# Layer 0's feed-forwards: expert outputs added to the residual times their weight

**Trace summary.** How to read it: one execution, slowest core, us unless ns; L and a number is a source line. 1 busy time by engine, 2 the same in 40 slices (tenths; PEclk the granted TensorE clock), 3 DMA queues, 4 the chain that set the end, 5 groups by cost and what they waited for, 6 DMA issues and landing times. The chain is left out here.

```text
span 894.3 us, 11525 instructions; the slowest of 8 cores (879.2 to 894.3 us)
## 1 busy us (share of the span) xinstructions
PE 728.4 (81%) x3947; PEld 404.1 (45%) x3947; DVE 584.4 (65%) x1247; ACT 495.8 (55%) x751; POOL 368.2 (41%) x272
## 2 busy tenths in 40 slices
PE   3656689998777889988887579976998899999757
PEld 1312334432333574546473222324766566666445
DVE  5657889999656454225545199968665966665374
ACT  3775156678432634574643189964882354465446
POOL 3900579999511014301003107915105256556350
PEclk9859899999887999999797799996997999999869
DMA  5482385250002330000228786002000000000000
GB/s 135 152 127 34 93 175 128 43 114 8 1 0 90 119 95 0 1 1 1 95 95 283 171 235 134 7 7 81 1 0 1 1 2 1 1 2 1 1 1 12
DMA packets 34532, 54.80 MB, mean 61 GB/s; under 512 B 6745, under 2 KB 23771, under 8 KB 33582
## 3 DMA queue, kind: packets, MB, share of 16 engines
q1 hardware_dynamic: 33409, 53.23, 23.4%
q10 hardware_dynamic: 1064, 0.84, 0.3%
HBM read 45.20 MB, written 7.80 MB: 59 GB/s over the span
## 5 line engine op out<-in xcount | busy, mean ns | idle before, releaser
L1416 POOL TENSOR_TENSOR l0aa_e<-l0aa_e,l0aa_et 128x1024 f32<-128x1024 f32 (+1 forms) x53 | 112.4, 2153 | 18.7 <-DMA l0aa_et<-l0a_table 13.8
L2578 POOL TENSOR_TENSOR l1b_total<-l1b_total,l1b_e 128x448 f32<-128x448 f32 (+6 forms) x105 | 73.9, 734 | 55.5 <-ACT l1b_e L2724 55.1
L3265 ACT ACTIVATE l1aa_e<-l1aa_e 128x1536 f32<-128x1536 f32 x48 | 71.2, 1484 | 17.0 <-DVE l1aa_e L3295 12.9
L1236 DVE TENSOR_REDUCE l0a_low<-l0aa_pP 128x8 f32<-128x1024 f32 x62 | 73.4, 1218 | 9.8 <-PE l0aa_pP L1230 8.9
L128 POOL TENSOR_TENSOR ahead_ln_rstd<-ahead_ln_var_eps,minus_half 128x4 f32<-128x4 f32 x6 | 7.6, 1271 | 168.4 <-DVE ahead_ln_var_eps L77 168.4
L1550 ACT ACTIVATE l0aa_e<-l0aa_pS 128x512 f32<-128x512 f32 x108 | 60.7, 593 | 23.7 <-PE l0aa_pS L1457 14.8
L2724 ACT ACTIVATE l1b_e<-l1b_bank 128x512 f32<-128x512 f32 x56 | 33.1, 593 | 40.8 <-DVE l1b_bank L2636 40.5
L3297 DVE SCALAR_TENSOR_TENSOR l1aa_e<-l1aa_pS,l1a_ceiling 128x1536 f32<-128x1536 f32 x32 | 53.6, 1752 | 0.0
L1457 PE MATMUL l0aa_pS<-l0a_qs,l0a_ks 128*128 128x512 bf16 (+2 forms) x192 | 47.2, 332 | 7.3 <-ACT l0aa_e L1550 3.6
L1223 PE MATMUL l0aa_pP<-l0a_ks,l0a_qs 128*128 128x512 bf16 (+3 forms) x166 | 40.6, 351 | 11.7 <-DVE l0a_low L1236 5.9
L3227 PE MATMUL l1aa_pS<-l1a_qs,l1a_ks 128*128 128x512 bf16 (+3 forms) x192 | 39.4, 328 | 11.9 <-DVE l1aa_e L3295 6.4
(11 more groups left out here) (533 smaller groups left out, 1853.5 us busy)
## 6 DMA issues: line engine op xcount, KB each, us to landing
f_wB<-l0f_weights SPq DMA_DIRECT2D x16, 512.0 KB, 7.0
l0aa_et<-l0a_table SPq DMA_DIRECT2D x4, 1536.0 KB, 9.9
l1b_near_q<-n_L_attn_b_near_by_query SPq DMA_DIRECT2D x1, 3072.0 KB, 13.9
l0aa_et<-l0a_table SPq DMA_DIRECT2D x4, 512.0 KB, 11.5
l_w<-in_L_ffn_w SPq DMA_DIRECT2D x2, 1024.0 KB, 8.6
l0a_qs<-l0a_qd SPq DMA_DIRECT2D x4, 384.0 KB
l0a_ks<-l0a_kd SPq DMA_DIRECT2D x4, 384.0 KB
l1a_ceiling<-in_causal_ceiling SPq DMA_DIRECT2D x1, 1536.0 KB, 11.7
```

The lines of the kernel that those rows point to most:

```text
L1236: return nc.vector.tensor_reduce(low, bank.rearrange("p (u t) -> p u t", t=P), AX.X, ALU.min)
L1416: nc.gpsimd.tensor_tensor(es, es, t, ALU.mult).then_inc(multiplied, heads)
L2578: nc.gpsimd.tensor_tensor(rows, rows, e[:, s - 2, at:at + LOCAL - kb * HALF], ALU.add).then_inc(added, 1)
L3265: nc.scalar.activation(es, es, ACT.Exp, scale=1 / ROOT).then_inc(e_done, 1)
```

**Starting point.**

| | before |
|---|---|
| median of 3 runs | 895.6 us (895.07 to 920.76) |
| the profiled execution's own time | 896.09 us |
| its span on the profiled core, the slowest | 894.3 us |
| spans of the 8 cores | 879.2 to 894.3 us |
| granted TensorE clock of the profiled core | 0.918 of full speed |
| PE busy | 728.4 us (81%) |
| DVE busy | 584.4 us (65%) |
| ACT busy | 495.8 us (55%) |
| POOL busy | 368.2 us (41%) |
| the first feed-forward | 281.5 to 330.9 us of the span |
| the second ends at | 468.5 us of the span |
| granted clock, 280 to 300, 300 to 327 us | 0.74, 0.94 |

**Reference program.**

```python
def _L0_ffn_ref(x, gate_w, lb_bias, w1, w2, cfc, cproj):
    logits = jnp.einsum('btd,ed->bte', x, gate_w)
    _, idx = jax.lax.top_k(logits + lb_bias, K)
    sel_logits = jnp.take_along_axis(logits, idx, axis=-1)
    w = jax.nn.sigmoid(sel_logits)
    w = w / (jnp.sum(w, axis=-1, keepdims=True) + 1e-06)
    ...
    we = jnp.einsum('nke,nk->ne', onehot, wf)
    hidden = jnp.square(jax.nn.relu(jnp.einsum('nd,ehd->neh', xf, w1)))
    expert_out = jnp.einsum('neh,edh->ned', hidden, w2)
    moe_out = jnp.einsum('ned,ne->nd', expert_out, we).reshape(Bx, Tx, Dx)
    sh = jnp.square(jax.nn.relu(jnp.einsum('btd,hd->bth', x, cfc)))
    shared = jnp.einsum('bth,dh->btd', sh, cproj)
    return moe_out + shared
...
x = x + _L0_ffn_ref(_layernorm(x, axis=-1), L0_ffn_gate_w, ...)
x = x + _L0_attn_b_ref(_layernorm(x, axis=-1), ...)
x = x + _L0_ffn_ref(_layernorm(x, axis=-1), L0_ffn_gate_w, ...)
```

**Change tried.** A down's result is no longer summed in PSUM. Each expert's output goes to one of three banks, with tokens on the partitions, and DVE adds it to `x` block by block, times the token's weight, which is then a number per partition. The weights stay in `we` as the gate wrote them: their transposes, copies, the store and the broadcast loads go. The banks for the ups become three instead of four, and the downs run on another schedule (`downs_due`).

```diff
--- before.py
+++ after.py
@@ -510,13 +510,23 @@
             turn_back(groups - 1)
 
 
-def l0_ffn(nc, x, C, tag, we_dram, ahead=None):
+def l0_ffn(nc, x, C, tag, ahead=None):
 
 
     E = 8
     HT = E + 1
-    RING, HIDDEN, LAG = 4, 10, 7
+    RING, HIDDEN, SUMS = 3, 10, 3
     N = GROUPS * HT
+    PER_GROUP = E * GROUP_BLOCKS + 1
+
+    def downs_due(n):
+
+        return max(0, n - 5) + max(0, n - 8) // 2
+
+    def summed(n):
+
+        return n // HT * PER_GROUP + n % HT * GROUP_BLOCKS
+
     with ExitStack() as ctx:
         def sb(name, shape, dt=F32):
             return ctx.enter_context(nc.sbuf_tensor(f"{tag}_{name}", shape, dt))
@@ -532,23 +542,18 @@
         A = ln_ahead(sem)
         xt = sb("xt", [P, GROUPS, GROUP])
         rT = sb("rT", [P, HIDDEN, GROUP])
-        hT = sb("hT", [P, RING, GROUP])
         G8 = [P, GROUP_BLOCKS, E]
-        lg, sc, eq, sel1, sel2, sg, we = (sb(n, G8) for n in ("lg", "sc", "eq", "sel1", "sel2", "sg", "we"))
+        lg, sc, eq, sel1, sel2, sg = (sb(n, G8) for n in ("lg", "sc", "eq", "sel1", "sel2", "sg"))
+        we = sb("we", [P, GROUPS, GROUP_BLOCKS, E])
         mx, den = sb("mx", [P, GROUP_BLOCKS]), sb("den", [P, GROUP_BLOCKS])
-        weT = sb("weT", [E, 2, GROUP])
-        wB = sb("wB", [P, 2, E, GROUP])
         pH = [pb(f"pH{i}", [P, GROUP]) for i in range(RING)]
-        pY = [pb(f"pY{i}", [P, GROUP]) for i in range(2)]
+        pY = [pb(f"pY{i}", [P, GROUP]) for i in range(SUMS)]
         pT, pG = pb("pT", [P, GROUP]), pb("pG", [P, GROUP])
 
         ln_step, ln_ve, ln_rough = sem("ln_step"), sem("ln_ve"), sem("ln_rough")
         xn_ready, xT_done, xt_ready, lg_done = sem("xn_ready"), sem("xT_done"), sem("xt_ready"), sem("lg_done")
         g_step, lg_ready, sg_ready = sem("g_step"), sem("lg_ready"), sem("sg_ready")
-        we_done, weT_ready, wb_used = sem("we_done"), sem("weT_ready"), sem("wb_used")
-        we_out = [sem("we_out0"), sem("we_out1")]
-        we_in = [[sem(f"we_in{par}_experts{e}") for e in range(0, E, 2)] for par in (0, 1)]
-        h_done, r_ready, s_ready, hT_used, x_done = (sem(n) for n in ("h_done", "r_ready", "s_ready", "hT_used", "x_done"))
+        h_done, r_ready, s_ready, y_done, x_summed = (sem(n) for n in ("h_done", "r_ready", "s_ready", "y_done", "x_summed"))
         G_STEPS = 18
 
         block = ctx.enter_context(nc.Block())
@@ -557,13 +562,6 @@
         def _(sp):
             if ahead is not None:
                 ahead(sp)
-            for g in range(GROUPS):
-                par = g % 2
-                sp.wait_ge(weT_ready, g + 1)
-                sp.dma_start(we_dram[par], weT[:, par, :]).then_inc(we_out[par], 16)
-                sp.wait_ge(we_out[par], 16 * (g // 2 + 1))
-                for e in range(0, E, 2):
-                    sp.dma_start(wB[:, par, e:e + 2], we_dram[par:par + 1, e:e + 2].broadcast_to([P, 2, GROUP])).then_inc(we_in[par][e // 2], 16)
 
         @block.gpsimd
         def _(pool):
@@ -620,26 +618,27 @@
                 steps.done(nc.vector.tensor_reduce(den[:], sg[:], AX.X, ALU.add))
                 steps.done(nc.vector.tensor_scalar(den[:], den[:], 1e-6, None, ALU.add))
                 steps.done(nc.vector.reciprocal(mx[:], den[:]))
-                if gn:
-                    dve.wait_ge(we_done, gn)
-                steps.done(nc.vector.tensor_tensor(we[:], sg[:], bcast(mx[:], E), ALU.mult))
+                steps.done(nc.vector.tensor_tensor(we[:, gn], sg[:], bcast(mx[:], E), ALU.mult))
                 steps.close()
 
-            def weigh(g, e):
+            def add_expert(g, e):
 
                 n = g * HT + e
-                dve.wait_ge(s_ready, n + 1)
-                if e % 2 == 0:
-                    dve.wait_ge(we_in[g % 2][e // 2], 16 * (g // 2 + 1))
-                if n >= RING:
-                    dve.wait_ge(hT_used, n - RING + 1)
-                nc.vector.tensor_tensor(hT[:, n % RING, :], rT[:, n % HIDDEN, :], wB[:, g % 2, e, :], ALU.mult).then_inc(wb_used, 1)
-
-            def finish(g):
-
-                dve.wait_ge(hT_used, (g + 1) * HT)
+                dve.wait_ge(y_done, n + 1)
+                for k in range(GROUP_BLOCKS):
+                    xs = x[:, (g + 1) * GROUP_BLOCKS + k, :]
+                    if e:
+                        dve.wait_ge(x_summed, summed(n - 1) + k + 1)
+                    nc.vector.scalar_tensor_tensor(xs, pY[n % SUMS][:, k * P:(k + 1) * P], we[:, g, k, e:e + 1], xs,
+                                                   ALU.mult, ALU.add).then_inc(x_summed, 1)
+
+            def add_shared(g):
+
+                n = g * HT + E
+                dve.wait_ge(y_done, n + 1)
+                dve.wait_ge(x_summed, summed(n))
                 xs = x[:, (g + 1) * GROUP_BLOCKS:(g + 2) * GROUP_BLOCKS, :]
-                nc.vector.tensor_tensor(xs, xs, pY[g % 2][:].rearrange("p (k d) -> p k d", d=DIM), ALU.add).then_inc(x_done, 1)
+                nc.vector.tensor_tensor(xs, xs, pY[n % SUMS][:].rearrange("p (k d) -> p k d", d=DIM), ALU.add).then_inc(x_summed, 1)
 
             ln_steps, gs = Steps(dve, ln_step, LN_STEPS, 0), [Steps(dve, g_step, G_STEPS, gn) for gn in (0, 1)]
             ln_first(ln_steps, 1)
@@ -649,21 +648,20 @@
             ln_second(ln_steps, 1)
             for g in range(GROUPS):
                 for e in range(E):
-                    weigh(g, e)
+                    add_expert(g, e)
                     if g == 0 and e == 1:
                         gate_first(gs[1], 1)
                     if g == 0 and e == 2:
                         gate_second(gs[1])
                     if g == 0 and e == 3:
                         gate_weights(gs[1], 1)
-                    if g and e == 2:
-                        finish(g - 1)
+                    if g == 1 and e == 2:
+                        ln_ahead_first(nc, dve, x, C, A)
                     if g == 1 and e == 4:
-                        dve.wait_ge(x_done, 1)
-                        ln_ahead_first(nc, dve, x, C, A)
-                    if g == 1 and e == 6:
                         ln_ahead_second(nc, dve, x, C, A)
-            finish(GROUPS - 1)
+                add_shared(g)
+                if g == 0:
+                    dve.wait_ge(x_summed, PER_GROUP)
 
         @block.scalar
         def _(act):
@@ -675,18 +673,10 @@
                 act.wait_ge(lg_ready, gn + 1)
                 nc.scalar.activation(sg[:], lg[:], ACT.Sigmoid).then_inc(sg_ready, 1)
 
-            def to_weT(gn):
-                act.wait_ge(we_done, gn + 1)
-                nc.scalar.activation(weT[:, gn % 2, :], pT[0:E, :], ACT.Copy).then_inc(weT_ready, 1)
-
             def relu(n):
                 act.wait_ge(h_done, n + 1)
                 if n >= HIDDEN:
-                    g, f = (n - HIDDEN) // HT, (n - HIDDEN) % HT
-                    if f < E:
-                        act.wait_ge(wb_used, g * E + f + 1)
-                    else:
-                        act.wait_ge(hT_used, (g + 1) * HT)
+                    act.wait_ge(y_done, n - HIDDEN + 1)
                 nc.scalar.activation(rT[:, n % HIDDEN, :], pH[n % RING][:], ACT.Relu).then_inc(r_ready, 1)
 
             def square(n):
@@ -696,13 +686,9 @@
             to_xt(0)
             for n in range(N):
                 relu(n)
-                if n == 11:
-                    to_weT(1)
                 square(n)
                 if n == 0:
                     gate_sigmoid(0)
-                if n == 2:
-                    to_weT(0)
                 if n == 5:
                     to_xt(1)
                 if n == 7:
@@ -714,7 +700,7 @@
 
                 if gn:
                     pe.wait_ge(xn_ready, gn)
-                    pe.wait_ge(weT_ready, gn)
+                    pe.wait_ge(xt_ready, gn)
                 for k in range(GROUP_BLOCKS):
                     ins = nc.tensor.transpose(pT[:, k * P:(k + 1) * P], xn[gn][:, k, :], C["ident"][:])
                 ins.then_inc(xT_done, 1)
@@ -729,14 +715,6 @@
                                            start=True, stop=True)
                 ins.then_inc(lg_done, 1)
 
-            def weights_T(gn):
-
-                pe.wait_ge(g_step, (gn + 1) * G_STEPS)
-                pe.wait_ge(xt_ready, gn + 1)
-                for k in range(GROUP_BLOCKS):
-                    ins = nc.tensor.transpose(pT[0:E, k * P:(k + 1) * P], we[:, k, :], C["ident"][:])
-                ins.then_inc(we_done, 1)
-
             def up(n):
 
                 if n >= RING:
@@ -745,33 +723,26 @@
 
             def down(n):
 
-                g, f = n // HT, n % HT
-                if f < E:
-                    pe.wait_ge(wb_used, g * E + f + 1)
-                else:
-                    pe.wait_ge(s_ready, (g + 1) * HT)
-                hidden = hT[:, n % RING, :] if f < E else rT[:, n % HIDDEN, :]
+                pe.wait_ge(s_ready, n + 1)
+                if n >= SUMS:
+                    pe.wait_ge(x_summed, summed(n - SUMS + 1))
                 for k in range(GROUP_BLOCKS):
```

(21 more changed lines are left out.)

**Estimate beforehand.** The prediction took the weights' trip to hold back the downs in both layer-0 feed-forwards, with PE setting the pace from there. Gains of 6.4 and 6 us, together about 12.5 us, gave 883 us, between 877 and 890.

**Effect.** Run time went down by 1.6%.

The changed kernel takes 884.3 us (median of 4 runs, 883.14 to 886.43) against 897.1 us for the kernel before in the same comparison: a ratio of 0.9839, with a 95% interval of 0.9801 to 0.9877, so about 1.6% faster. The profiled execution has a span of 883.1 us on its slowest core, against 894.3 us.

What follows compares the result with a forecast made beforehand.

Steps and rivals of the forecast that it cites:

- the sum: Layer-0 feed-forwards: adds PE's 18 downs and 11 ups, about 27 us, and DVE's work; last addition at about 324.5.
- The first down, 6.7 us earlier: First layer-0 feed-forward: the first matmul down moves from about 301.2 to about 294.5 us.
- 1.1 us for an expert's four multiply-adds: DVE in both feed-forwards: four 128x128 multiply-adds take 1.1 us, 17.6 us a stage against 10.5 us before.
- the way to a slower kernel, 0.48 us each: DVE becomes the limit: 0.48 us instead of 0.28 each, 13 us more a stage, kernel about 908 us; slower 0.05.
- The end of a stage, 6.4 and 6 us earlier: Both feed-forwards: the first's last addition moves from 330.9 to about 324.5 us, 6.4 us; the second gains 6 us.
- The kernel's time, 883 us: Whole kernel: both stages together save about 12.5 us, giving 883 us, between 877 and 890.
- Nothing behind them waits for a fixed time, so it carries to the end: Behind the two feed-forwards: their whole gain, about 12.5 us, reaches the kernel's end.

**Why the prediction was right.**

**The main cause.** The weights, stored in DRAM and read back broadcast to all partitions (the trip), held back the first matmul down of each feed-forward, and the change removes that wait. In the kernel before, the first token group's weights were ready at 291.1 us, yet DVE waited 7.32 us in the first stage and 6.53 us in the second for them to come back from DRAM. With nothing but the wait dropped from the kernel before, the two stages fell from 47.6 and 46.0 us to 42.7 and 42.0 us, as means over the cores, which is 8.8 of the 9.8 us that the change took off them. The kernel took 890.5 us, a gain of 1.0% where the change gained 1.6%. With the trip and its wait put back into the changed kernel, it took 896.3 us, as long as before (ratio 0.9987, 0.9963 to 1.001). The trip's work without the wait cost 0.9 us in the first stage of the changed kernel and 1.8 us in the second, and the wait on top of it another 4.0 and 1.2 us.

The slowest core of the kernel before shows the store (`l0f_weights`, 16 KB), the loads that wait for it (`f_wB`, 512 KB each), the first down and the second:

```profile
292.77 0.30 SPq L563 DMA_DIRECT2D l0f_weights<-f_weT  x1
294.24 2.41 SPq L566 DMA_DIRECT2D f_wB<-l0f_weights  x4
...
301.15 2.08 PE L755 MATMUL f_pY<-l_w,f_hT 128*128 128x128 f32 x8 [3.38 <-DVE f_hT L636]
...
304.52 1.05 PE L755 MATMUL f_pY<-l_w,f_hT 128*128 128x128 f32 x8
```

The loads were issued 1.47 us after the store, and DVE began at 300.41 us, 6.17 us behind the first load's issue and 7.64 us behind the store's. The Trainium skill, "DMA: Bandwidth & Descriptors", section "Anatomy of one DMA — SWDGE (gpsimd) path", puts the fixed cost of one DMA that GpSimd issues at about 2.0 us, most of it the receipt of the written data. A store and loads that wait for it would pay that twice, an estimate of 4 us from that page before any data has moved. The DMAs here are issued by SP and not by GpSimd, and the store was done in less than that figure, within 1.47 us; the measured 7.64 us are what counts.

**What the wait cost besides its length: not in the sum.** When PE began the first down after standing still for 3.38 us, its clock was low. That down took 2.08 us where the next took 1.05 us, and the two matmuls up between them 1.67 us instead of 1.02 us, 1.7 us more in all. The windows of the same core show length, busy times of PE, PEld, DVE, ACT and POOL, then PE's granted clock, 0.59 right behind the wait, the DMA share and GB/s:

```profile
301.00:305.00 4.00, 3.85 (x15) 3.02 (x16) 3.59 (x16) 0.50 (x2) 0.00 (x0) 0.59 0.56 229
305.00:310.00 5.00, 5.00 (x31) 3.42 (x29) 4.40 (x12) 3.43 (x7) 0.00 (x0) 1.00 0.01 3
```

From the first down to the end of the first stage PE was granted 0.90 to 0.95 of its clock on the cores of the kernel before, and 1.00 on all of the changed kernel. The prediction had the clock at nothing. The first stage in its two parts, as means over the cores, in us:

| | to the first down | from there to the end | the stage |
|---|---|---|---|
| before | 18.4 | 29.2 | 47.6 |
| before, the wait dropped | 15.9 | 26.8 | 42.7 |
| changed | 12.7 | 29.6 | 42.3 |
| changed, one addition for each expert | 13.0 | 27.9 | 40.9 |

Dropping the wait shortens both parts. The changed kernel reaches its first down another 3.2 us earlier and takes 2.8 us longer from there, in part because the second group's gate logits now come behind the first down and in part because of DVE's multiply-adds (1.7 us less with one addition for each expert). So the new place of the weights and the new order of the downs together bring 0.4 us beyond the dropped wait in this stage, and 0.6 us in the second.

**The first down, 6.7 us earlier: right.** The sum set it 13.0 us into the stage, and it came 12.9 us into it (19.6 before), on the slowest core of each profile. On the mean core it came 5.7 us earlier (18.4 and 12.7 us).

**1.1 us for an expert's four multiply-adds: right.** They took 1.12 us alone and 1.06 us in a row (sixteen in 4.23 us), 17.4 us a stage. The estimate came from four other instructions of 128x128 with scalars per token; reading PSUM and waiting on a semaphore that was already set added nothing. That is why the way to a slower kernel, 0.48 us each, did not come about.

**The end of a stage, 6.4 and 6 us earlier: right on the slowest core, in part by luck.** There it was 6.9 and 5.8 us. The sum filled DVE, from its first multiply-add on, with 28.5 us of work without a pause, and the stage did end 28.5 us behind it. But DVE was busy for only 24.9 us of them and waited for PE for 2.6 us: work that was put too high and waits that were left out cancelled. For PE the sum said 27 us from the first down on, where its own 29 matmul groups of 0.88 us make 25.5; PE was busy for 27.3 us. PE and DVE did end close together (40.9 and 42.5 us into the stage), as the sum had them, and with DVE's four multiply-adds exchanged for one addition, a stage got only 1.4 or 1.1 us shorter. The mean core gained less, 5.3 and 4.5 us, because the kernel before had first stages of 46.2 to 49.8 us on different cores. After the change the first stage took 42.5 us on seven cores.

**The kernel's time, 883 us: 884.3 us measured, closer than its terms.** The forecast took the gain of one slow core, 12.5 us, off 895.6 us. On the mean core the two stages and the attention between them gained 8.9 us and the whole span 10.2 us (889.5 to 879.3 us), of which 1.3 us came in stages that the change does not touch. The medians were 12.8 us apart, as the kernel before took 897.1 us in that comparison.

**The order of the downs: no term of its own in the sum, and it mattered.** The sum used the earlier first down, but it priced PE and DVE by their totals, as if they could always be kept busy together. With the downs in the old order the changed kernel's first stage took 45.4 us instead of 42.3 us on the cores that kept their clock, since DVE, with 1.1 us for an expert, was left idle early and fell behind at the end. The new order (the first down an up earlier, and two downs behind every second up from the eleventh on) is what lets the sum by totals hold. Without it the first stage would have kept 2.2 of its 5.3 us.

**"Nothing behind them waits for a fixed time, so it carries to the end": missed by 0.9 us.** The attention between the feed-forwards took 91.1 us on every core but one (91.2), against 90.2 us. The windows of the kernel before (core 2), from the first down to the stage's end and then the start of the attention, with the columns as above:

```profile
301.00:330.90 29.90, 27.41 (x168) 21.38 (x168) 17.36 (x55) 12.87 (x22) 1.39 (x1) 0.94 0.32 102
331.80:334.10 2.30, 2.29 (x20) 2.30 (x21) 1.42 (x10) 0.23 (x1) 1.70 (x4) 1.00 0.03 7
```

The same view of the changed kernel, core 4, from just behind the first down to the start of the attention, and the start of the attention:

```profile
294.00:323.20 29.20, 26.04 (x166) 20.05 (x165) 24.70 (x103) 15.18 (x27) 1.04 (x2) 1.00 0.00 1
323.20:327.20 4.00, 3.99 (x21) 4.00 (x22) 2.65 (x17) 0.32 (x1) 2.00 (x4) 0.58 0.02 4
```

And the attention's first matmuls in the timelines, before (core 2):

```profile
331.81 2.02 PE L1103 MATMUL l0b_pA<-l0b_wf,l0b_wqkT 128*128 128x128 f32 x16 [1.67 <-PEq L54]
```

and after (core 4):

```profile
323.21 3.63 PE L1074 MATMUL l0b_pA<-l0b_wf,l0b_wqkT 128*128 128x128 f32 x16 [2.44 <-PEq L54]
```

The granted clock was 1.00, the full 2.4 GHz, at the start of the attention before, and 0.58 after, that is mostly the lower level of 1.2 GHz, and the same sixteen matmuls took 3.63 us instead of 2.02 us. What PE did ahead of them differs: in the changed kernel it stood still for 2.44 us while DVE finished the last experts, against 1.67 us; with one addition for each expert it stood still for 2.01 us, the matmuls took 2.02 us and the attention 90.1 us. So DVE's multiply-adds cost 1.0 us in the attention behind the stage, less than the 1.6 us that the sixteen matmuls lose on this core. Standing still is not the whole of it: with the trip and its wait put back into the changed kernel PE stood still for 2.52 us on seven cores, and on two of these the matmuls took 2.02 us all the same and the attention 90.2 us, as on core 0:

```profile
323.84 2.02 PE L1108 MATMUL l0b_pA<-l0b_wf,l0b_wqkT 128*128 128x128 f32 x16 [2.52 <-PEq L54]
```

The Trainium skill, "TensorE: Matmul & The Clock Gate", section "What's actually happening", says that the throttled clock is the default and that activity releases it. The rows above agree in kind: 0.59 behind PE's 3.38 us of waiting and 1.00 once it had worked again, 0.58 behind 2.44 us of standing still; the two cores with 2.02 us matmuls behind 2.52 us of it are not explained.

**What to carry to other kernels.**

Put a weight where it is a scalar per partition, so that it needs no transposes and no broadcast: here 6.9 us more of DVE work in a stage (17.4 against 10.5 us) bought the end of a wait whose removal alone took 4 to 5 us off the stage, and DVE had been idle in that wait. Price such a change by when the first dependent matmul can start, and then check that the engine that takes the new work can be fed evenly: with the downs in the old order 3 of 5.3 us would have been lost. To test a suspected wait, keep its transfer and let nothing read it: that tells the wait's cost from the cost of the work and the traffic. Count with the wait what it does to the clock of the engine that stands still: here the matmuls right behind it took 1.7 us more on the slowest core.

**What the runs showed of the hardware.**

The trip's length varied: a load of `wB` took from 5.8 to 10.3 us from issue to landing on one core of the run in which nothing waited for it, and the first stage differed by 3.6 us between cores in the kernel before and by 7.0 us (44.5 to 51.5 us) in the changed kernel with the trip and its wait put back, where with one addition for each expert and no trip the cores agree within 0.1 us (0.2 us in the second stage).

And 0.4 us more of standing still at a stage's end (2.44 against 2.01 us) went with a granted clock of 0.58 instead of 1.00 in the matmuls behind it on the core shown; on the eight cores of the changed kernel, all with 2.44 or 2.45 us of standing still, the sixteen matmuls took 2.8 to 3.7 us. How much of that is the standing still and how much PE's thinner load ahead of it was not told apart, and two cores that stood still for 2.52 us kept the full clock.
